# Half-width one-hots, layer-two relus on VectorE, and a new order for the last two tiles of a recommender tower

**Trace summary.** The page is one execution under the profiler, slowest core; times in us unless marked ns, Lnnn a source line. Parts: engine busy times, 40 slices in busy tenths (PEclk is TensorE's granted clock), DMA queues, the critical chain, the costliest instruction groups (busy, mean ns, idle before and its releaser), DMA issues.

```text
span 113.3 us, 2667 instructions
## 1 busy us (share of the span) xinstructions
PE 103.7 (92%) x1044; PEld 90.0 (79%) x1044; DVE 72.0 (64%) x173; ACT 74.5 (66%) x172; POOL 70.2 (62%) x63
## 2 busy tenths in 40 slices
PE   4997999999999999998999999968999698995992
PEld 3656888888888888957999999947999497994990
DVE  3699899999999999994079605930069420195000
ACT  5489999889999799793069315873068722197322
POOL 2777888788787788888776777777777400000000
PEclk9999999999999999999999999999999999999999
DMA  1879999997688996283221121122212100000000
GB/s 32 272 192 310 381 368 328 348 326 260 202 213 272 185 381 195 46 195 119 65 56 46 46 75 46 52 54 61 54 46 62 54 0 6 0 9 0 0 0 1
DMA packets 8434, 15.18 MB, mean 134 GB/s; under 512 B 2147, under 2 KB 2147, under 8 KB 8422
## 3 DMA queue, kind: packets, MB, share of 16 engines
q1 hardware_dynamic: 6630, 11.34, 32.4%
q0 software_dynamic: 1792, 3.67, 11.9%
HBM read 15.00 MB, written 0.00 MB: 132 GB/s over the span
## 4 chain that ended last, share of the span: by engine, by line
PE 43%; DVE 36%; ACT 8%; issue 6%; DMA 4%; SPq 1%; DVEq 0%
DVE onehot L494 23%; PE gram_ps L292 14%; PE hid_ps L304 10%; DVE parts L497 7%; DVE pairs L455 4%; ACT pairs L455 4%; PE hid_ps L260 4%; DMA table_sb<-padded 4%; PE gram_ps L251 3%; PE hid_ps L299 3%; PE turn_ps L272 3%; DVE feat L446 2%; PE turn_ps L304 2%; PE hid_ps L336 2%; PE gram_ps L355 1%
## 5 line engine op out<-in xcount | busy, mean ns | idle before, releaser
L224 POOL DMA_INDIRECT rows<-tbl,index x56 | 69.5, 1240 | 18.4 <-issue 16.8
L251 PE MATMUL gram_ps<-onehot,parts 128*128 128x512 f32 (+1 forms) x192 | 45.3, 388 | 1.0 <-ACT onehot L587 0.7
L251 PEld LDWEIGHTS gram_ps<-onehot,parts 128*128 128x128 f32 x192 | 34.8, 192 | 9.6 <-ACT onehot L587 1.7
L455 DVE COPY pairs<-gram_ps 32x128 f32<-32x128 f32 (+1 forms) x64 | 18.1, 283 | 23.2 <-PE gram_ps L292 22.2
L494 DVE TENSOR_SCALAR onehot<-ids_sb,row_id 128x512 fp32r<-128x512 int32 (+1 forms) x77 | 31.6, 478 | 0.4 <-PE gram_ps L251 0.3
L455 ACT COPY pairs<-gram_ps 32x128 f32<-32x128 f32 (+1 forms) x64 | 16.6, 259 | 16.6 <-PE gram_ps L292 15.7
L292 PEld LDWEIGHTS gram_ps<-feat 128*64 128x64 f32 x512 | 15.8, 138 | 2.0 <-issue 1.9
L292 PE MATMUL gram_ps<-feat 128*64 128x54 f32 x512 | 16.2, 222 | 1.3 <-issue 1.3
L304 PE MATMUL hid_ps<-pairs,w_sb 128*128 128x128 f32 x112 | 14.9, 276 | 0.1
L497 DVE TENSOR_TENSOR parts<-table_sb,parts 128x1024 fp32r<-128x1024 f32 x12 | 14.5, 1212 | 0.0
L581 ACT CAST parts<-table_sb 128x512 fp32r<-128x512 f32 x24 | 13.8, 623 | 0.8 <-DMA table_sb<-padded 0.8
(11 more groups left out here) (43 smaller groups left out, 47.6 us busy)
## 6 DMA issues: line engine op xcount, KB each, us to landing
table_sb<-padded SPq DMA_DIRECT2D x24, 256.0 KB, 5.4
ids_sb<-ids_rows SPq DMA_DIRECT2D x10, 256.0 KB, 5.0
w_sb<-w SPq DMA_DIRECT2D x5, 256.0 KB, 5.1
rows<-tbl,index POOLq DMA_INDIRECT x56, 4.4
w_sb<-w SPq DMA_DIRECT2D x1, 512.0 KB, 4.2
dense_rows<-dense_t SPq DMA_DIRECT2D x1, 256.0 KB, 6.2
dense_sb<-dense_pair_columns SPq DMA_DIRECT2D x1, 256.0 KB, 6.1
index<-ids SPq DMA_DIRECT2D x1, 52.0 KB, 1.8
```

The source lines that it names most:

```text
L224: pool.indirect_dma_start(rows[:, t, n, :], None, tables[f], bass.IndirectOffsetOnAxis(ap=index[:, t, f:f + 1], axis=0),).then_inc(gathere ...
L251: last = nc.tensor.matmul(lookup_bank(n), parts[n % 2][:, part, c * DIM:(c + 1) * DIM], onehot[n % 2][:, c, 0:samples(n)].rearrange("p (a ...
L455: return copy(to.rearrange("p (i j) n -> p i j n", j=2), source.rearrange("p n i j -> p i j n"))
```

**Old kernel.**

- time, median of 3 runs: 115.37 us (115.07 to 117.05)
- the profiled execution's own time, its span: 115.07 us, 113.3 us
- TensorE busy: 103.7 us (92%)
- VectorE busy: 72.0 us (64%)
- ScalarE busy: 74.5 us (66%)
- GpSimd busy: 70.2 us (62%), last gather issued at 88.50 us
- granted TensorE clock: 1.0 of full speed all through
- chain that ended last: VectorE one-hots 23%, gram matmuls 14%, layer-one matmuls 10%, splits 7%

**Task.**

```python
e = jnp.stack([tbl_0[ids[:, 0]], ..., tbl_25[ids[:, 25]]], axis=1)
combined = jnp.concatenate([dense_features[:, None, :], e], axis=1)     # 512 x 27 x 128
interactions = jnp.einsum('bfd,bgd->bfg', combined, combined)
z = interactions[:, iu, ju]                                              # 351 pairs, iu < ju
h = jnp.concatenate([z, r_dense_features], axis=1)
h = jnp.maximum(h @ W_top1 + b_top1, 0.0)                                # 479 -> 512
h = jnp.maximum(h @ W_top2 + b_top2, 0.0)                                # 512 -> 256
y = h @ W_top3                                                           # 256 -> 1
```

**Change tried.**

- The ids for the gathers (`index`) are loaded by ScalarE's queue instead of SyncE's.
- For the last two tables (`n >= WHOLE`) the one-hots that `look_up` needs are made for samples 0 to 255 alone. The chunks for samples 256 to 511 are all made by VectorE afterwards (`rest_onehot`), and `look_up_rest` waits for them.
- The two copies of the dense rows into `feat` go from VectorE to ScalarE, ahead of table 8's casts.
- The relus of layer two of tiles 0 to 2 go from ScalarE to VectorE, behind the pair copies of the next tile (for tile 2: ahead of those of tile 3).
- Turn 11 goes ahead of chunk 1 of layer one of tile 1.
- All of tile 2 (layers one to three) goes ahead of gram 3. For tile 3, the products of layer one with the dense features come first, with ten throw-away matmuls (`keep_warm`) among them, and the products with the pairs of all four chunks follow the pair copies.

The diff, cut to its core:

```diff
@@ -51,7 +51,7 @@
 TURNED_BEHIND = [[], [], [0], [1], [], [2], [3], [], [4], [], [], [5]]
-WARM_UPS = [2, 3]
+WARM_UPS = [2, 3, 10]
@@ -158,6 +158,7 @@
         distance_set = sem("distance_set")
         lookup_done = sem("lookup_done")
         lookup_out = sem("lookup_out")
+        rest_onehot_set = sem("rest_onehot_set")
         rest_done = sem("rest_done")
         rest_out = sem("rest_out")
         dense_out = sem("dense_out")
@@ -178,12 +179,14 @@
         y_out = sem("y_out")
         stored = sem("stored")
+        def samples(n):
+            return BATCH if n < WHOLE else HALF_BATCH
+
         block = ctx.enter_context(nc.Block())
         @block.sync
         def _(sp):
             sp.dma_start(first_ids_i[:, :], ids_rows[0:SPREAD, :]).then_inc(first_ids_in, 16)
-            sp.dma_start(index[:, :, :], ids).then_inc(index_in, 16)
             for n in range(LOOKUPS):
                 if n >= RING:
                     sp.wait_ge(low_set, n - RING + 1)
@@ -229,9 +232,6 @@
         @block.tensor
         def _(pe):
-            def samples(n):
-                return BATCH if n < WHOLE else HALF_BATCH
-
             def lookup_bank(n):
                 return lookup_ps[n % 2][:, 0:samples(n) // STEP, :]
@@ -257,6 +257,8 @@
             def look_up_rest(n):
                 for part in range(PARTS):
                     for c in range(ROW_CHUNKS):
+                        if part == 0:
+                            pe.wait_ge(rest_onehot_set, (n - WHOLE) * ROW_CHUNKS + c + 1)
                         last = nc.tensor.matmul(hid_ps[n % 2][:, :, :], parts[n % 2][:, part, c * DIM:(c + 1) * DIM],
                                                 onehot[n % 2][:, c, HALF_BATCH:].rearrange("p (a b) -> p a b", b=P),
                                                 start=(part == 0 and c == 0),
@@ -336,17 +338,6 @@
                     last = nc.tensor.matmul(y_ps, w3_sb[:, k:k + 1], hid2[:, k, :],
                                             start=(k == 0), stop=(k == CHUNKS2 - 1))
                 last.then_inc(y_done, 1)
-
-            def last_layer1(t, c):
-                if c == 2:
-                    pe.wait_ge(hid2_out, CHUNKS2 * t)
-                elif c == 3:
-                    pe.wait_ge(y_out, t)
-                layer1_dense(t, c, last_hid1_ps[c])
-                if c == 0:
-                    pe.wait_ge(pairs_out_v, t + 1)
-                    pe.wait_ge(pairs_out_s, 2 * t + 2)
-                layer1_pairs(t, c, last_hid1_ps[c])
             def last_layers(t):
                 for k in range(CHUNKS1):
@@ -408,8 +399,8 @@
             layer3(0)
             layer1(1, 0)
+            turn(11)
             layer1(1, 1)
-            turn(11)
             gram(2)
             layer1(1, 2)
             turn(12)
@@ -419,21 +410,25 @@
             turn(13)
             layer3(1)
-            layer1(2, 0)
-            layer1(2, 1)
+            for c in range(CHUNKS1):
+                layer1(2, c)
             turn(14)
-            layer1(2, 2)
-            turn(15)
-            gram(3)
-            layer1(2, 3)
             for k in range(CHUNKS1):
                 layer2(2, k)
-
-            last_layer1(3, 0)
+            turn(15)
             layer3(2)
-            last_layer1(3, 1)
-            last_layer1(3, 2)
-            last_layer1(3, 3)
+            gram(3)
+
+            pe.wait_ge(hid2_out, CHUNKS2 * 3)
+            for c in range(CHUNKS1 - 1):
+                layer1_dense(3, c, last_hid1_ps[c])
+            pe.wait_ge(y_out, 3)
+            keep_warm(WARM_UPS[2])
+            layer1_dense(3, CHUNKS1 - 1, last_hid1_ps[CHUNKS1 - 1])
+            pe.wait_ge(pairs_out_v, 4)
+            pe.wait_ge(pairs_out_s, 8)
+            for c in range(CHUNKS1):
+                layer1_pairs(3, c, last_hid1_ps[c])
             last_layers(3)
         def ids_of(n):
@@ -491,22 +486,31 @@
                 if n >= 2:
                     dve.wait_ge(lookup_done, n - 1)
                 for c in range(DVE_CHUNKS[n]):
-                    nc.vector.tensor_scalar(onehot[n % 2][:, c, :], ids_of(n), row_id[:, c:c + 1],
-                                            None, ALU.is_equal).then_inc(onehot_set_v, 1)
+                    nc.vector.tensor_scalar(onehot[n % 2][:, c, 0:samples(n)], ids_of(n)[:, 0:samples(n)],
+                                            row_id[:, c:c + 1], None, ALU.is_equal).then_inc(onehot_set_v, 1)
                 dve.wait_ge(high_set, 2 * n + 2)
                 nc.vector.tensor_tensor(parts[n % 2][:, 1, :], table_sb[n % RING][:, :],
                                         parts[n % 2][:, 0, :].bitcast(fp32), ALU.subtract).then_inc(low_set, 1)
                 for k in TURNED_BEHIND[n - 2] if n >= 2 else []:
                     if k % 2 == 0:
                         turned_out(k)
-                if n == 6:
-                    dve.wait_ge(dense_in, 16)
-                    nc.vector.tensor_copy(feat[:, :, DENSE_SLOT, :], dense_rows[:, :].rearrange("p (m j) -> p m j", j=BLOCK)).then_inc(dense_out, 1)
-            nc.vector.tensor_copy(feat[:, :, AGAIN + DENSE_SLOT, :], dense_rows[:, :].rearrange("p (m j) -> p m j", j=BLOCK))
-            for t in range(2):
+
+            def repeat(t):
                 dve.wait_ge(turn_out_v, 2 * t + 1)
                 tile = feat[:, bass.ts(t, P // BLOCK), :, :]
                 nc.vector.tensor_copy(tile[:, :, AGAIN:AGAIN + GROUP, :], tile[:, :, 0:GROUP, :]).then_inc(again_set, 1)
+
+            def rest_onehot(n):
+                for c in range(ROW_CHUNKS):
+                    nc.vector.tensor_scalar(onehot[n % 2][:, c, HALF_BATCH:], ids_of(n)[:, HALF_BATCH:],
+                                            row_id[:, c:c + 1], None, ALU.is_equal).then_inc(rest_onehot_set, 1)
+
+            def relu2(t):
+                dve.wait_ge(small_in, 64)
+                for c in range(CHUNKS2):
+                    dve.wait_ge(hid2_done, t * CHUNKS2 + (c + 1))
+                    nc.vector.tensor_scalar(hid2[:, c, :], hid2_ps[c], b2_sb[:, c:c + 1], 0.0,
+                                            ALU.add, ALU.max).then_inc(hid2_out, 1)
             def pairs_out(t):
                 dve.wait_ge(gram_done, t + 1)
@@ -524,14 +528,21 @@
                 bring_out_turned(nc.vector.tensor_copy, k)
                 bring_out_turned(nc.vector.tensor_copy, k, AGAIN).then_inc(turn_out_v, 1)
+            repeat(0)
+            for n in range(WHOLE, LOOKUPS):
+                rest_onehot(n)
+            repeat(1)
             pairs_out(0)
             turned_out(6)
             first_turned_out(8)
             pairs_out(1)
+            relu2(0)
             turned_out(10)
             pairs_out(2)
+            relu2(1)
             first_turned_out(12)
             turned_out(14)
+            relu2(2)
             pairs_out(3)
         @block.scalar
@@ -539,9 +550,8 @@
             def lookup_result(n):
                 act.wait_ge(lookup_done, n + 1)
-                samples = BATCH if n < WHOLE else HALF_BATCH
-                nc.scalar.copy(feat[:, 0:samples // BLOCK, LOOKUP_SLOT + n, :],
-                               lookup_ps[n % 2][:, 0:samples // STEP, :].rearrange("p a (m j) -> p (a m) j", j=BLOCK)
+                nc.scalar.copy(feat[:, 0:samples(n) // BLOCK, LOOKUP_SLOT + n, :],
+                               lookup_ps[n % 2][:, 0:samples(n) // STEP, :].rearrange("p a (m j) -> p (a m) j", j=BLOCK)
                                ).then_inc(lookup_out, 1)
             def rest_result(n):
@@ -561,10 +571,12 @@
                 if n == 0:
                     act.wait_ge(row_id_cast, 2)
                 for c in range(DVE_CHUNKS[n], ROW_CHUNKS):
-                    last = nc.scalar.activation(distance[:, c - DVE_CHUNKS[n], :], ids_of(n), ACT.Square,
+                    last = nc.scalar.activation(distance[:, c - DVE_CHUNKS[n], 0:samples(n)],
+                                                ids_of(n)[:, 0:samples(n)], ACT.Square,
                                                 bias=minus_row_id[:, c:c + 1])
                 last.then_inc(distance_set, 1)
+            act.dma_start(index[:, :, :], ids).then_inc(index_in, 16)
             act.wait_ge(one_set, 1)
             nc.scalar.activation(scratch[:, :], one[:, :], ACT.Square)
             act.wait_ge(spread_done, 2)
@@ -576,6 +588,11 @@
                     for k in TURNED_BEHIND[n - 2]:
                         if k % 2 == 1:
                             turned_out(k)
+                if n == 8:
+                    act.wait_ge(dense_in, 16)
+                    for slot in (DENSE_SLOT, AGAIN + DENSE_SLOT):
+                        last = nc.scalar.copy(feat[:, :, slot, :], dense_rows[:, :].rearrange("p (m j) -> p m j", j=BLOCK))
+                    last.then_inc(dense_out, 1)
                 for h in range(2):
                     act.wait_ge(table_in[h][n], 16)
                     nc.scalar.copy(parts[n % 2][:, 0, h * HALF:(h + 1) * HALF],
@@ -584,8 +601,8 @@
```

(23 more changed lines are left out.)

**Forecast.** VectorE's one-hots and splits were to bound the kernel to about 52 us, ScalarE close behind, then TensorE and pair copies in turn. 0.36 + 1.3 + 1.5 + 0.7 + 1.65 - 3.1 = 2.4 us gained: 112.9 us, range 111.4 to 114.5.

**Outcome.** Run time went down by 1.5%.

| | before | after |
|---|---|---|
| time, median | 115.37 us | 113.44 us (113.00 to 118.25, 12 runs) |
| ratio, after to before | | 0.9854, 95% interval 0.9817 to 0.9892 |
| the profiled execution, its span | 115.07 us, 113.3 us | 113.41 us, 111.6 us |

The change makes the kernel 1.5% faster. The ratio leaves out executions that were disturbed, such as the one of 118.25 us.

A forecast was written before the change was run, and what follows sets the result against it.

The forecast's parts named there:

- Index transfer off the first queue: Start of the kernel: the index transfer leaves SyncE's queue ahead of the first table, 0.36 us off the chain.
- Half-width one-hots: Last two tables: 13 one-hots at 0.24 us instead of 0.41 give back 2.1 us, counted as 1.3.
- The dense copies on ScalarE: Lookups, table 8: dense copies in ScalarE's queue, named within the rival as a risk; no gain counted.
- Relu of layer two on VectorE: Ahead of layer three, tiles 0 and 1: following VectorE's pair copies directly gives back 0.75 us, twice.
- Turn 11 and the gaps: Ahead of gram 2: turn 11 before a layer-1 chunk hides 0.55 us; with small gaps, 0.7 us.
- Tile 2's last products ahead of gram 3: Tail: 3.1 us more on TensorE's path ahead of gram 3, 1.65 us back behind the last pair copies.
- work which leaves the shadow of the pair copies: Tail: tile 2's last layer-one chunk and layer two, formerly under the last pair copies (4.77 us), now ahead of gram 3.
- The rival that the prediction named: Lookups and tail: ScalarE eats the lookups' gain, work out of the shadow costs full length; about 116.5 us, no separate chance.
- ScalarE ending the lookups: Rival's half: ScalarE, with dense copies queued at table 8, sets the end of the lookups and eats their gain.
- The gathers end early enough for the new order: Tail: claim that the gathers end in time for the new order; no size given.

**Why the prediction was right.**

The forecast was 112.9 us, 2.4 us gained; measured were 113.44 us and 1.9 us gained. Direction and range were right, and so was the sum's form: gains ahead of the tail, a loss in it. The gains ahead of the tail were forecast at 3.86 us and came to 3.69, the loss in the tail at 1.45 us and came to 2.0. Within the first of them errors cancelled, by luck: every term was somewhat too high, and one gain was not in the sum. In the order of the program:

- *Index transfer off the first queue, forecast at 0.36 us:* 0.20, by the start of the third table's one-hots (11.82 to 11.62 us). The ids of the first two tables were cast later than before (2.42 us instead of 2.15), and these now begin the chain.
- *Half-width one-hots, forecast at 2.1 us on VectorE and counted as 1.3 because ScalarE would stand behind:* 1.14, for another reason. One at 256 samples takes 0.31 to 0.32 us (2.27 us for seven, 16 in 5.02 us), not the 0.24 that was estimated, against 0.41 at 512. ScalarE did not set the end of the lookups; the last products waited 0.17 us for VectorE's split. So the size of the operation was the error, and the discount hid it by luck. The Trainium skill, "VectorE: DVE Perf Modes", section "The TRN2 errata — SBUF-src ops pay a fixed extra latency per instruction", says that VectorE's operations on SBUF sources run slower than specified by a fixed cost per instruction, not by a constant factor. The trace agrees: half the elements took 0.77 of the time.
- *The dense copies on ScalarE,* seen only as a risk, were a gain: the lead grew from 0.20 to 0.57 us where VectorE's copy of 0.47 us fell away (one-hots of the eighth table at 31.04 instead of 31.61), and ScalarE made up for its 1.23 us. This and the index transfer are read from the two traces; neither was run by itself.
- *Relu of layer two on VectorE, forecast at 0.75 us twice:* 0.69 and 0.69. With the two relus put back on ScalarE the same stretches were 0.69 and 0.67 us longer. *Turn 11 and the gaps, forecast at 0.7:* 0.6.
- *Tile 2's last products ahead of gram 3, forecast at 3.1 us lost and 1.65 won back:* 3.45 lost and 1.45 won back. In the chain the chunk of layer one (1.11), layer two (1.80) and layer three (0.60) are 3.51 us by themselves, so their length was priced too low. Layer three also waits 0.56 us for its relu with nothing else for TensorE to do, but the 0.55 us that TensorE waited ahead of gram 3 before are gone in exchange.

By the traces the terms add up to 0.20 + 0.37 + 1.14 + 0.69 + 0.60 + 0.69 - 3.45 + 1.45 = 1.69 us, the store's lead in the profile.

The main cause of the outcome is thus a front that is 3.7 us faster and a tail that gives back 2.0. Both halves were run by themselves. The new order of tiles 2 and 3 alone made the kernel before 2.0 us slower (117.41 us, ratio 1.0206, 1.0113 to 1.0300). With the gathers replaced by plain transfers, the changed kernel took 113.25 us, the same with the old tail 110.96, the kernel before 115.38; there the front alone is worth 4.4 us by the medians and 3.77 by the fastest executions, and the tail costs 2.3. That work which leaves the shadow of the pair copies costs its full length was the right mechanism; it was priced 0.35 us too low, and what it was exchanged for 0.2 too high. The rival that the prediction named had this cost too; its other half, ScalarE ending the lookups, did not happen.

"The gathers end early enough for the new order" was right: the last turn did not wait for its rows. It misses a point that the runs showed: for the old order behind the new front they end barely early enough, and in one traced execution they did not. With its gathers and the old tail the changed kernel took 113.67 us in the median (112.32 to 117.07), not the 111.4 that its order promises. In that kernel's slowest execution a turn in the lookups waited 3.19 us for late rows, and TensorE's granted clock fell to 0.50 behind the wait; with turns moved one table later, turn 15 waited 0.34 us for the last gather in an execution of 111.38 us. How the loss in the other executions divides between the two ends of GpSimd's queue and the clock isn't settled: only one execution of each kernel has a trace.

**What to carry to other kernels.**

Work that ran under another engine's long copies cost nothing here; moved ahead of what starts those copies, it cost its whole length, 3.45 us, and what it clears behind them (1.45 us) has to be weighed against that. A sum of gains and losses should be read stage by stage, from the lead at each landmark: this change hides 2.0 us that a look at the total would never show. And when one engine is made faster, look at the slowest feeder next: behind the faster front and with the old tail, the last gathers came onto the path in the one fast execution that was traced.

**What the runs showed of the hardware.**

- **Gathers are issued more slowly beside VectorE's splits.** One issue on GpSimd takes 0.94 us where VectorE mostly copies out of PSUM (17 gathers from 60 to 80 us, mean 0.94, highest 0.95). While VectorE makes one-hots and splits in SBUF (10 to 50 us) the mean was 1.62 us before and 1.43 after, single ones up to 4.40 in other runs, sometimes three in a row. One-hots alone don't do that. In the changed kernel VectorE makes 16 half-width ones without a pause, and the three issues that lie wholly beside them took 0.94 to 0.95 us:

```profile
49.91 5.02 DVE L505 TENSOR_SCALAR onehot<-ids_sb,row_id 128x256 fp32r<-128x256 int32 x16
...
52.36 0.95 POOL L227 DMA_INDIRECT rows<-tbl,index  x1 [0.30 <-issue]
```

In the eight traces with gathers no issue without a split beside it took more than 1.28 us, and each one of more than 1.35 overlapped a split (the subtraction of two SBUF operands). Some issues beside a split took 0.95 us all the same, and 4.40 is longer than a split's 1.21; no run shows why. The same program ahead of gram 0 reached it at 51.55, 52.20 and 57.24 us. The Trainium skill, "SBUF — State Buffer", section "SBUF: two separate sides", says that GpSimd, which writes the descriptors of such transfers, is locked out of a port it shares with VectorE while some VectorE operations run, and that transfers from another queue escape it. The runs agree in part: with plain transfers from SyncE's queue, four runs of the changed kernel with the old tail lay within 0.36 us, but those of the changed kernel within 0.92 and those of the kernel before within 2.06.

- **TensorE's clock fell behind thin stretches, in some executions.** In the changed kernel with its turns one table later, TensorE had nothing to do from 50 to 52 us; the granted clock was 0.50 (1.2 GHz of 2.4) from 52 to 58 us, and gram 0 took 6.06 us instead of 4.06. In the changed kernel with the old tail, behind the turn's wait of 3.19 us, it was 0.50 from 26 to 30 us and 0.91 over the lookups as a whole. With the gathers gone from the kernel before, it was 0.57 from 51 to 54 us and 0.86 from 54 to 57, behind 3 us with 9 matmuls; in the profile of the kernel before, with 13 matmuls in the same 3 us, it stayed at 1.00. In the changed kernel's profile it was at 0.9 or more in every slice.
